# Turning an attention chunk to tokens by three transposes and an add on VectorE, in place of a float32 matmul with a constant

## The chip, the cores and the metric

The kernel runs on one core of one Trainium2 chip. The metric is the device time of one execution in microseconds (us), lower is better; three runs of the kernel before are given, and their median counts. The engines are named as in the profile: PE (TensorE, matmuls), PEld (its weight loads, which overlap PE), DVE (VectorE), ACT (ScalarE), POOL (GpSimd) and SP (SyncE, here the queue of DMAs).

## What is computed

Two layers on a batch of 4 images of 384 channels and 48 x 48 pixels, all in float32. The first layer is a depthwise 7 x 7 convolution with batch norm, a layer norm, and attention with 8 heads of 48 over the 2304 pixels of an image, to whose queries the convolution's result is added; then a projection and a residual. The second layer is a depthwise convolution, a layer norm, and a two-layer MLP with a global response norm. Only the attention is touched here:

```python
q = q + local_q
attn = jax.nn.softmax(jnp.einsum('bhnd,bhmd->bhnm', q, k) * scale, axis=-1)
out = jnp.einsum('bhnm,bhmd->bhnd', attn, v)
out = out.transpose(0, 2, 1, 3).reshape(B, N, C)
```

## The kernel before

The program is a row of stages, each a block of its own with one instruction stream written by hand for each engine: convolution, q/k/v, attention (`attend_stage`), projection, convolution, MLP. The change is in `attend_stage` alone.

Attention goes over 32 heads (4 images x 8). A head has 6 chunks of 384 queries; a chunk takes 9 steps, and a step handles 256 keys, so that a head is 54 steps. Matmul operands are split into a rounded high part and a low part. In step n the engines do this, each in the order written, and each waits on semaphores for what it needs:

- PE: four matmuls of scores into one half of the double buffer `ps_s` (L995, function `scores`); two matmuls of the next head's row maxima into `ps_m` (L977, `maxima`); at some steps `combine` (L1017); then four matmuls of step n - 4 that add e_hi and e_lo times v into `ps_o` (L1009, `products`).
- ACT: the exponential from `ps_s` into `e_full` (L883), and the rounded part `e_hi` of the step before (L852). Neither waits for `maxima`. After a chunk's last product `take_out` copies `ps_o` to `o_t` (L858).
- DVE: the maximum over `ps_m` (L915); at odd steps the low part `e_lo` of step n - 2 (L908); at some steps `normalise` (L930, L933).
- POOL: the low part `e_lo` of the even steps (L842), as soon as `e_hi` of that step is there.

`ps_m` has no second buffer: `maxima` of a step waits until DVE has reduced that of the step before. From step 12 of a head on, the maxima are of the head after it; in steps 0 to 11 they finish the head's own. In the last head there are none from step 12 on.

What the change touches is the end of a chunk. `v` carries 96 columns for a head (two halves of 48, whose sum is wanted) and a column of ones, so `o_t` holds 97 rows: two halves and the sum of the exponentials, by 384 queries. `combine` (L1017) multiplies each third of `o_t` with a constant `comb` (97 x 49, made once on POOL) that adds the halves and turns the result to tokens, in float32: three matmuls, which the chip runs as six passes. `normalise` (L930, L933) then takes the reciprocal of the sums and multiplies, reading `ps_x` in PSUM, into `o_tok`, which SP stores.

```python
COMB_AT = {PAIRS * c + PAIRS - 1 + LAG + 2: c for c in range(NCH)}
```

With PAIRS = 9 and LAG = 4 this is steps 14, 23, 32, 41 and 50 of a head and step 5 of the next: an odd combine at 5, 23 and 41, where DVE also has an `e_lo`, and an even one at 14, 32 and 50. There are 192 combines.

Of the kernel before, what the change touches and what calls it, by code (L numbers as in the profile page):

```python
# [16 lines left out]
P = 128  # L17
CT = C // P
HEADS, HD = 8, 48
CHUNK = 384  # L20
NCH = N // CHUNK
# [19 lines left out]
def f32(ap):  # L41

    return ap.bitcast(F32)
# [28 lines left out]
def at_least(eng, sem, count):  # L72

    if not isinstance(count, int) or count > 0:
        eng.wait_ge(sem, count)
# [577 lines left out]
def attend_stage(nc, ident, q_in, k_in, v_in, out, nb=B):  # L653
# [11 lines left out]
    ROW = 2 * HD  # L665
# [15 lines left out]
    with ExitStack() as ctx:  # L681
        def sb(name, shape, dt=F32):
            return ctx.enter_context(nc.sbuf_tensor(f"a_{name}", shape, dt))

        def psum(name, shape):
            return ctx.enter_context(nc.psum_tensor(f"a_{name}", shape, F32))

        def sem(name):
            return ctx.enter_context(nc.semaphore(f"a_{name}"))
# [8 lines left out]
        o_t = sb("o_t", [ROW + 1, 2, CHUNK])  # L698
        r_sum = sb("r_sum", [P, 2, 3])
        o_tok = sb("o_tok", [P, 2, 3, HD])  # L700
        mx_part = sb("mx_part", [P, 2, QT, NCH])
        mx = sb("mx", [P, 2, QT])
        mx_row = sb("mx_row", [HQ, 2, P])
        comb = sb("comb", [ROW + 1, HD + 1])

        ps_s = psum("ps_s", [P, 2, 2, 512])
        ps_o = psum("ps_o", [P, 512])
# [1 line left out]
        ps_x = psum("ps_x", [P, 512])  # L709

        q_k_hi_in, k_lo_in, v_in_sem = sem("q_k_hi_in"), sem("k_lo_in"), sem("v_arrived")
        made_pool, made_dve, made_k_lo = sem("made_pool"), sem("made_dve"), sem("made_k_lo")
        mx_done = [sem("mx_done_even"), sem("mx_done_odd")]
        mx_red = [sem("mx_red_even"), sem("mx_red_odd")]
        mx_fin = sem("mx_fin")
# [3 lines left out]
        o_done, o_out, comb_done, r_made, o_made, stored = (sem("o_done"), sem("o_out"), sem("comb_done"),  # L719
                                                            sem("r_made"), sem("o_made"), sem("stored"))  # L720
# [15 lines left out]
        def slot(par, n):  # L736

            return (par * STEPS + n) % SLOTS
# [5 lines left out]
        def bodies(body, eng):  # L744

            body(-1, 1, main=False, prev=False, nxt=True)
            body(0, 0, main=True, prev=False, nxt=True)
            for h in range(1, NHEAD - 1):
                body(h, h % 2, main=True, prev=True, nxt=True)
            body(NHEAD - 1, 1, main=True, prev=True, nxt=False)  # L750
            body(NHEAD, 0, main=False, prev=True, nxt=False)

        def max_bank(h, u):

            if isinstance(h, int) and h == 0 and u < AHEAD and u % 3:
                return ps_s[:, u % 3 - 1, :, 0:CHUNK]
            return ps_m[:, :, 0:CHUNK]

        def max_unit(h, par, n, main, nxt):

            if n >= MAX_FROM and nxt:
                return h + 1, 1 - par, n - MAX_FROM
            if n < MAX_FROM and main:
                return h, par, n + STEPS - MAX_FROM
            return None
# [55 lines left out]
        @block.gpsimd  # L821
        def _(pool):
            for g in range(2):
                pool.memset(f32(k_lo[32:64, g]), 0.0).then_inc(made_k_lo, 1)
                pool.memset(f32(k_lo[96:128, g]), 0.0).then_inc(made_k_lo, 1)
                pool.wait_ge(made_k_lo, g * 2 + 2)
            pool.memset(comb[:], 0.0).then_inc(made_pool, 1)
            pool.wait_ge(made_pool, 1)

            pool.affine_select(out=comb[:, 0:HD], in_=comb[:, 0:HD], compare_op=ALU.not_equal, fill=1.0, base=0,  # L830
                               pattern=[[-1, HD]], channel_multiplier=1).then_inc(made_pool, 1)
            pool.wait_ge(made_pool, 2)
            pool.affine_select(out=comb[:], in_=comb[:], compare_op=ALU.not_equal, fill=1.0, base=-HD,
                               pattern=[[-1, HD + 1]], channel_multiplier=1).then_inc(made_pool, 1)

            def body(h, par, main, prev, nxt):
                for n in range(STEPS):
                    if main and n in ON_POOL:
                        pool.wait_ge(e_hi_made, h * STEPS + n + 1)
                        at_least(pool, o_done, h * STEPS + n - SLOTS + 1)  # L840
                        e = slot(par, n)
                        pool.tensor_tensor(e_lo[:, e], e_full[:, e], f32(e_hi[:, e]), ALU.subtract).then_inc(lo_pool, 1)  # L842

            bodies(body, pool)
# [51 lines left out]
        @block.vector  # L896
        def _(dve):
            dve.memset(f32(v[:, :, :, ROW:ROW + 1]), 1.0).then_inc(made_dve, 1)
            for g in range(2):
                dve.memset(f32(q[32:64, g]), 0.0).then_inc(made_dve, 1)  # L900
                dve.memset(f32(k_hi[32:64, g]), 1.0).then_inc(made_dve, 1)
                dve.memset(f32(k_hi[96:128, g]), 1.0).then_inc(made_dve, 1)

            def lo_of(h, par, n):
                dve.wait_ge(e_hi_made, h * STEPS + n + 1)
                at_least(dve, o_done, h * STEPS + n - SLOTS + 1)
                e = slot(par, n)
                dve.tensor_tensor(e_lo[:, e], e_full[:, e], f32(e_hi[:, e]), ALU.subtract).then_inc(lo_dve, 1)  # L908

            def maxima(h, par, u):  # L910
                t, pair = divmod(u, NCH // 2)
                if u == 0:
                    at_least(dve, mx_fin, (h - 1) * 2)
                dve.wait_ge(mx_done[u % 2], h * HALF + u // 2 + 1)
                dve.tensor_reduce(mx_part[:, par, t, 2 * pair:2 * pair + 2], max_bank(h, u), AX.X,  # L915
                                  ALU.max).then_inc(mx_red[u % 2], 1)

            def fold(h, par, half):

                tiles = slice(half * HQ, (half + 1) * HQ)  # L920
                for odd in range(2):
                    dve.wait_ge(mx_red[odd], h * HALF + ((half + 1) * HALF + 1 - odd) // 2)
                at_least(dve, row_turned, (h - 1) * 2)
                dve.tensor_reduce(mx[:, par, tiles], mx_part[:, par, tiles], AX.X, ALU.max).then_inc(mx_fin, 1)

            def normalise(h, c):
                dve.wait_ge(comb_done, h * NCH + c + 1)
                at_least(dve, o_made, h * NCH + c - 1)
                sums = ps_x[:, 0:3 * (HD + 1)].rearrange("p (t d) -> p t d", d=HD + 1)
                dve.reciprocal(r_sum[:, c % 2, :].unsqueeze(2), sums[:, :, HD:HD + 1]).then_inc(r_made, 1)  # L930
                dve.wait_ge(r_made, h * NCH + c + 1)
                at_least(dve, stored, (h * NCH + c - 1) * 16)
                dve.tensor_tensor(o_tok[:, c % 2], sums[:, :, 0:HD],  # L933
                                  r_sum[:, c % 2, :].unsqueeze(2).to_broadcast([P, 3, HD]), ALU.mult).then_inc(o_made, 1)

            def body(h, par, main, prev, nxt):
                for n in range(STEPS):
                    unit = max_unit(h, par, n, main, nxt)
                    if unit is not None:
                        maxima(*unit)  # L940
                    if prev and n < 2 and n - 2 + STEPS in ON_DVE:
                        lo_of(h - 1, 1 - par, n - 2 + STEPS)
                    if main and n >= 2 and n - 2 in ON_DVE:
                        lo_of(h, par, n - 2)
                    if main and n in COMB_AT:
                        normalise(h, COMB_AT[n])
                    if prev and n + STEPS in COMB_AT:
                        normalise(h - 1, COMB_AT[n + STEPS])
                    if nxt and n == FOLD_0_AT:
                        fold(h + 1, 1 - par, 0)  # L950
                    if main and n == FOLD_1_AT:
                        fold(h, par, 1)

            bodies(body, dve)

        @block.tensor
        def _(pe):
            pe.wait_ge(made_pool, 3)
            pe.wait_ge(made_dve, MADE)
            pe.wait_ge(made_k_lo, 4)  # L960
            free = [None]
# [51 lines left out]
            def combine(h, c):  # L1013
                take_ps_x(o_made, h * NCH + c + 1)
                pe.wait_ge(o_out, h * NCH + c + 1)
                for t in range(3):
                    last = pe.matmul(ps_x[:, t * (HD + 1):(t + 1) * (HD + 1)], o_t[:, c % 2, t * P:(t + 1) * P],  # L1017
                                     comb[:], start=True, stop=True)
                last.then_inc(comb_done, 1)

            def turn(h, par, half):
# [632 lines left out]
```

## Time and profile before

| | us |
|---|---|
| median of three runs | 5624.83 |
| lowest and highest of them | 5623.9, 5631.85 |
| span of the profiled execution | 5616.7 |
| PE busy in the span | 5384.7 (96%) |
| ACT, DVE, POOL busy | 3918.6, 3777.4, 2102.2 |

The profile is of one execution; its span runs from the first to the last instruction, and the rest of a run's time lies around it. Attention takes the stretch from about 830 to 4053 us. A busy PE in this profile means that a matmul was under way; matmuls overlap each other, so a matmul's own duration is longer than the distance to the next. In the timeline a row is one instruction or several alike that follow each other: start, duration, engine, line, operation, output and inputs, count, and in brackets the idle time before it with what ended it.

### The profile page before, as it was taken

To read this page: it belongs to the slowest core of one execution; us is meant where nothing else is said; L and a number is where in the kernel's file an instruction comes from. 1 tells how busy PE (TensorE), PEld (TensorE's weight loads), DVE (VectorE), ACT (ScalarE), POOL (GpSimd) and SP (SyncE) were. 2 spreads that over 40 slices of the span, in tenths; PEclk is the share of its full clock that TensorE was granted. 3 is DMA by queue.
4 is the path that set the end of the run, shared out by engine and by line. 5 is a ranking of instruction groups with operands and counts; after the bars stand their busy time and mean duration, and the time that the engine had idled before them with its cause. 6 is when DMAs were issued, how large, how long until landed. Compare 5 with 4: busy or idle time off the path is not lost. (4 is left out here: it accounts for less than half of the span.)

```text
span 5616.7 us, 88790 instructions
## 1 busy us (share of the span) xinstructions
PE 5384.7 (96%) x31248; PEld 5133.8 (91%) x31248; DVE 3777.4 (67%) x5933; ACT 3918.6 (70%) x5629; POOL 2102.2 (37%) x1028
## 2 busy tenths in 40 slices
PE   7889989999999999999999999999897889999999
PEld 7879978999999999999999999999897878989898
DVE  4456657777777777777777777777554545655555
ACT  6755537888888888888888888888726754434353
POOL 0013324666666666666666666666500000000000
PEclk9999988999999999999999999999999999999999
DMA  4467852213131131312213122131185431111111
GB/s 133 126 175 252 263 193 49 36 31 56 31 56 31 35 52 30 56 31 39 48 31 56 31 43 44 31 56 31 31 274 145 127 75 30 52 34 47 39 39 47
DMA packets 516709, 419.25 MB, mean 75 GB/s; under 512 B 342896, under 2 KB 497200, under 8 KB 506672
## 3 DMA queue, kind: packets, MB, share of 16 engines
q1 hardware_dynamic: 488432, 379.21, 28.6%
q10 hardware_dynamic: 27840, 34.37, 1.8%
q8 instruction: 255, 4.18, 0.3%
q14 instruction: 182, 1.49, 0.1%
HBM read 252.72 MB, written 160.43 MB: 74 GB/s over the span
## 5 line engine op out<-in xcount | busy, mean ns | idle before, releaser
L842 POOL TENSOR_TENSOR a_e_lo<-a_e_full,a_e_hi 128x768 fp32r<-128x768 f32 x864 | 1942.4, 2248 | 1290.0 <-ACT a_e_hi L852 1290.0
L915 DVE TENSOR_REDUCE a_mx_part<-a_ps_m 128x2 f32<-128x768 f32 x1700 | 1627.7, 957 | 731.2 <-PE a_ps_m L977 717.9
L883 ACT ACTIVATE a_e_full<-a_ps_s 128x768 f32<-128x768 f32 x1728 | 1405.2, 813 | 462.9 <-PE a_ps_s L995 462.9
L852 ACT ACTIVATE a_e_hi<-a_e_full 128x768 fp32r<-128x768 f32 x1728 | 1450.3, 839 | 0.0
L995 PE MATMUL a_ps_s<-a_q,a_k_hi 113*128 113x384 f32 x3456 | 1170.6, 339 | 1.7 <-DVE a_mx_part L915 1.7
L995 PE MATMUL a_ps_s<-a_q,a_k_lo 113*128 113x384 f32 x3456 | 1167.8, 338 | 0.0
L1009 PE MATMUL a_ps_o<-a_e_hi,a_v 128*97 128x384 f32 x3456 | 916.2, 346 | 5.1 <-ACT a_o_t L858 3.8
L977 PE MATMUL a_ps_m<-a_k_hi,a_q 112*128 112x384 f32 x3400 | 881.3, 340 | 28.1 <-DMA a_q<-q_lo 27.4
L1009 PE MATMUL a_ps_o<-a_e_lo,a_v 128*97 128x384 f32 x3456 | 882.1, 336 | 0.0
L908 DVE TENSOR_TENSOR a_e_lo<-a_e_full,a_e_hi 128x768 fp32r<-128x768 f32 x864 | 825.0, 955 | 36.6 <-ACT a_e_hi L852 36.6
L995 PEld LDWEIGHTS a_ps_s<-a_q,a_k_hi 113*128 113x128 f32 x3456 | 650.0, 188 | 22.6 <-issue 2.2
L977 PEld LDWEIGHTS a_ps_m<-a_k_hi,a_q 112*128 112x128 f32 x3400 | 625.7, 190 | 36.2 <-issue 27.7
L995 PEld LDWEIGHTS a_ps_s<-a_q,a_k_lo 113*128 113x128 f32 x3456 | 653.9, 189 | 0.0
L1009 PEld LDWEIGHTS a_ps_o<-a_e_lo,a_v 128*97 128x97 f32 x3456 | 560.1, 162 | 43.1
L1009 PEld LDWEIGHTS a_ps_o<-a_e_hi,a_v 128*97 128x97 f32 x3456 | 530.2, 163 | 69.9 <-ACT a_o_t L858 38.6
L1345 ACT ACTIVATE m_h_hi<-m_hid 128x384 fp32r<-128x384 f32 x288 | 150.8, 525 | 328.4 <-DVE m_hid L1453 164.2
L250 DVE TENSOR_TENSOR c_x_lo<-c_x_raw,c_x_hi 128x288 fp32r<-128x288 f32 x192 | 135.3, 704 | 336.3 <-ACT c_x_hi L223 326.9
L1331 ACT ACTIVATE m_hid<-m_ps_h,m_par 128x384 f32<-128x384 f32 x288 | 165.2, 581 | 242.4 <-PE m_ps_h L1537 239.8
L1556 PE MATMUL m_ps_y<-m_h_hi,w_hi 128*128 128x384 f32 x864 | 302.7, 350 | 22.1 <-ACT m_h_hi L1345 9.1
L294 PE MATMUL c_acc<-c_x_hi,c_band_hi 128*128 128x336 f32 x1152 | 225.4, 332 | 101.2 <-issue 64.9
L208 ACT ACTIVATE c_res<-c_acc,c_shift,c_scale 128x336 f32<-128x336 f32 x192 | 190.3, 991 | 164.7 <-PE c_acc L294 164.3
L294 PEld LDWEIGHTS c_acc<-c_x_hi,c_band_hi 128*128 128x128 f32 x1152 | 182.2, 191 | 131.9 <-issue 116.8
(147 smaller groups left out, 7227.7 us busy)
## 6 DMA issues: line engine op xcount, KB each, us to landing
local<-c_res ACTq DMA_DIRECT2D x192, 168.0 KB, 2.3
v<-n_v SPq DMA_DIRECT2D x24, 1152.0 KB, 6.3
a_v<-v SPq DMA_DIRECT2D x32, 864.0 KB, 14.7
a_k_hi<-k_hi SPq DMA_DIRECT2D x63, 432.0 KB, 6.4
a_k_lo<-k_lo SPq DMA_DIRECT2D x63, 432.0 KB, 15.8
c_band_raw<-in_taps SPq DMA_DIRECT2D x768, 24.0 KB, 2.0
c_x_raw<-in_x_conv SPq DMA_DIRECT2D x96, 144.0 KB, 2.2
n_xc<-in_x SPq DMA_DIRECT2D x24, 576.0 KB, 6.4
```

What stands on the lines that cost most here:

```text
L208: act.activation(res[:, k].rearrange("p b r w -> p w r b"), acc[:, k, 0:nb * (RB + 1) * WB].rearrange("p (w r b) -> p w r b", r=RB + 1, b= ...
L294: last = pe.matmul(acc[:, k, 0:nb * (RB + 1) * WB], mat[:, k, (1 - o) * 3 + 2 - e].rearrange("p c s -> p (c s)"), x[:, k, e:e + WB, o:o + ...
L842: pool.tensor_tensor(e_lo[:, e], e_full[:, e], f32(e_hi[:, e]), ALU.subtract).then_inc(lo_pool, 1)
L852: act.activation(e_hi[:, slot(par, n)], e_full[:, slot(par, n)], ACT.Copy).then_inc(e_hi_made, 1)
L883: act.activation(e_full[:, slot(par, n)], ps_s[:, n % 2, :, 0:CHUNK], ACT.Exp, scale=float(HD) ** -0.5).then_inc(e_made, 1)
L908: dve.tensor_tensor(e_lo[:, e], e_full[:, e], f32(e_hi[:, e]), ALU.subtract).then_inc(lo_dve, 1)
L915: dve.tensor_reduce(mx_part[:, par, t, 2 * pair:2 * pair + 2], max_bank(h, u), AX.X, ALU.max).then_inc(mx_red[u % 2], 1)
L977: last = pe.matmul(bank[:, half], q[0:MROW, par, t * P:(t + 1) * P], k_hi[0:MROW, par, k0:k0 + CHUNK], start=True, stop=True)
L995: last = pe.matmul(ps_s[:, n % 2, t, 0:CHUNK], part[0:MROW + 1, par, keys], q[0:MROW + 1, par, cols], start=part is k_hi, stop=part is k_lo)
L1009: last = pe.matmul(ps_o[0:ROW + 1, 0:CHUNK], v[:, par, 2 * r + t, 0:ROW + 1], part[:, slot(par, n), t], start=r == 0 and j == 0 and t == 0 ...
L1331: act.activation(hid[:, f, c * CHUNK:(c + 1) * CHUNK], ps_h[:, f % 3, 0:CHUNK], ACT.Gelu, bias=par[:, 0, f:f + 1]).then_inc(h_made, 1)
L1556: last = pe.matmul(ps_y[:, m, 0:CHUNK], wp[:, f, m * P:(m + 1) * P], hp[:, n % 2], start=f == 0 and j == 0, stop=f == FT - 1 and j == 2)
```

## The change

`combine` turns each third of `o_t` (97 x 128) by a transpose with the identity that the kernel already has, instead of multiplying it with `comb`. The two halves then stand side by side in `ps_x`, and `normalise` adds them on DVE: a copy of one half to `o_sum` in SBUF, an add of the other half from PSUM, and the multiply, which now reads both its inputs from SBUF. The constant and its semaphore go.

```diff
-        comb = sb("comb", [ROW + 1, HD + 1])
+        o_sum = sb("o_sum", [P, 3, HD])
...
-            pool.memset(comb[:], 0.0).then_inc(made_pool, 1)
...
-            pool.affine_select(out=comb[:, 0:HD], in_=comb[:, 0:HD], compare_op=ALU.not_equal, fill=1.0, base=0,
-                               pattern=[[-1, HD]], channel_multiplier=1).then_inc(made_pool, 1)
...
             def normalise(h, c):
                 dve.wait_ge(comb_done, h * NCH + c + 1)
                 at_least(dve, o_made, h * NCH + c - 1)
-                sums = ps_x[:, 0:3 * (HD + 1)].rearrange("p (t d) -> p t d", d=HD + 1)
-                dve.reciprocal(r_sum[:, c % 2, :].unsqueeze(2), sums[:, :, HD:HD + 1]).then_inc(r_made, 1)
-                dve.wait_ge(r_made, h * NCH + c + 1)
+                turned = ps_x[:, 0:3 * (ROW + 1)].rearrange("p (t d) -> p t d", d=ROW + 1)
+                dve.reciprocal(r_sum[:, c % 2, :].unsqueeze(2), turned[:, :, ROW:ROW + 1]).then_inc(r_made, 1)
+                dve.tensor_copy(o_sum[:], turned[:, :, HD:ROW]).then_inc(r_made, 1)
+                dve.wait_ge(r_made, (h * NCH + c) * 3 + 2)
+                dve.tensor_tensor(o_sum[:], turned[:, :, 0:HD], o_sum[:], ALU.add).then_inc(r_made, 1)
+                dve.wait_ge(r_made, (h * NCH + c) * 3 + 3)
                 at_least(dve, stored, (h * NCH + c - 1) * 16)
-                dve.tensor_tensor(o_tok[:, c % 2], sums[:, :, 0:HD],
+                dve.tensor_tensor(o_tok[:, c % 2], o_sum[:],
                                   r_sum[:, c % 2, :].unsqueeze(2).to_broadcast([P, 3, HD]), ALU.mult).then_inc(o_made, 1)
...
-            pe.wait_ge(made_pool, 3)
...
                 for t in range(3):
-                    last = pe.matmul(ps_x[:, t * (HD + 1):(t + 1) * (HD + 1)], o_t[:, c % 2, t * P:(t + 1) * P],
-                                     comb[:], start=True, stop=True)
+                    last = pe.transpose(ps_x[:, t * (ROW + 1):(t + 1) * (ROW + 1)], o_t[:, c % 2, t * P:(t + 1) * P],
+                                        ident[0:ROW + 1, 0:ROW + 1])
```

On DVE, at an odd combine of the first head (step 23), the order of the kernel before is this; an x2 is the maximum of an even step and of the odd step after it.

```order
L915 TENSOR_REDUCE a_mx_part<-a_ps_m 128x2 x2
L908 TENSOR_TENSOR a_e_lo<-a_e_full,a_e_hi 128x768
L930 RECIPROCAL a_r_sum<-a_ps_x 128x3
L933 TENSOR_TENSOR a_o_tok<-a_ps_x,a_r_sum 128x144
L915 TENSOR_REDUCE a_mx_part<-a_ps_m 128x2 x2
```

After these, DVE goes on to the maximum of the next step. The same place on DVE in the changed kernel (its lines have moved up by some):

```order
L906 TENSOR_REDUCE a_mx_part<-a_ps_m 128x2 x2
L899 TENSOR_TENSOR a_e_lo<-a_e_full,a_e_hi 128x768
L921 RECIPROCAL a_r_sum<-a_ps_x 128x3
L922 COPY a_o_sum<-a_ps_x 128x144
L924 TENSOR_TENSOR a_o_sum<-a_ps_x,a_o_sum 128x144
L927 TENSOR_TENSOR a_o_tok<-a_o_sum,a_r_sum 128x144
L906 TENSOR_REDUCE a_mx_part<-a_ps_m 128x2 x2
```

Two instructions came in between the reciprocal and the multiply, and the multiply's first input moved from PSUM to SBUF; the order is otherwise the same. On PE the same step reads, before:

```order
L977 MATMUL a_ps_m<-a_k_hi,a_q 128x384 x2
L1017 MATMUL a_ps_x<-a_comb,a_o_t 128x49 x3
L1009 MATMUL a_ps_o<-a_e_hi,a_v 97x384 x2
L1009 MATMUL a_ps_o<-a_e_lo,a_v 97x384 x2
L995 MATMUL a_ps_s<-a_q,a_k_hi 128x384
```

And now:

```order
L970 MATMUL a_ps_m<-a_k_hi,a_q 128x384 x2
L1010 MATMUL a_ps_x<-ident,a_o_t 128x97 x3
L1002 MATMUL a_ps_o<-a_e_hi,a_v 97x384 x2
L1002 MATMUL a_ps_o<-a_e_lo,a_v 97x384 x2
L988 MATMUL a_ps_s<-a_q,a_k_hi 128x384
```

The three instructions keep their place between the maxima and the products; they are transposes with 97 columns now.

## Rows read from the trace of the kernel before

**Rows 1.** Busy time by engine (count), granted clock, DMA share; attention, 900 to 4000 us.

```profile
900.00:4000.00 3100.00, 3098.63 (x17961) 2972.79 (x17960) 2368.07 (x2945) 2654.85 (x3611) 1894.91 (x840) 1.00 0.23 40
```

**Rows 2.** Groups by line, 820 to 4060 us: count, busy us, mean ns, idle before.

```profile
L842 POOL TENSOR_TENSOR a_e_lo<-a_e_full,a_e_hi 128x768 fp32r<-128x768 f32 x864 | 1942.4, 2248 | 1290.0 <-ACT a_e_hi L852 1290.0
...
L977 PE MATMUL a_ps_m<-a_k_hi,a_q 112*128 112x384 f32 x3400 | 881.3, 340 | 28.1 <-DMA a_q<-q_lo 27.4 <-DVE a_mx_part L915 0.7
L908 DVE TENSOR_TENSOR a_e_lo<-a_e_full,a_e_hi 128x768 fp32r<-128x768 f32 x864 | 825.0, 955 | 36.6 <-ACT a_e_hi L852 36.6
...
L933 DVE TENSOR_TENSOR a_o_tok<-a_ps_x,a_r_sum 128x144 f32<-128x144 f32 x192 | 59.0, 307 | 6.6
```

**Rows 3.** Timeline of PE at an odd combine (thirteenth head, steps 23 and 25).

```profile
2105.78 0.52 PE L977 MATMUL a_ps_m<-a_k_hi,a_q 112*128 112x384 f32 x2
2106.13 0.77 PE L1017 MATMUL a_ps_x<-a_comb,a_o_t 97*128 97x49 f32 x6
...
2107.13 0.52 PE L1009 MATMUL a_ps_o<-a_e_lo,a_v 128*97 128x384 f32 x2
...
2109.97 0.52 PE L977 MATMUL a_ps_m<-a_k_hi,a_q 112*128 112x384 f32 x2
2110.32 0.52 PE L1009 MATMUL a_ps_o<-a_e_hi,a_v 128*97 128x384 f32 x2
2110.67 0.51 PE L1009 MATMUL a_ps_o<-a_e_lo,a_v 128*97 128x384 f32 x2
```

**Rows 4.** Timeline of DVE over the same steps, 23 to 26.

```profile
2107.21 0.95 DVE L908 TENSOR_TENSOR a_e_lo<-a_e_full,a_e_hi 128x768 fp32r<-128x768 f32 x1
2108.08 0.17 DVE L930 RECIPROCAL a_r_sum<-a_ps_x 128x3 f32<-128x3 f32 x1
2108.28 0.31 DVE L933 TENSOR_TENSOR a_o_tok<-a_ps_x,a_r_sum 128x144 f32<-128x144 f32 x1
2108.75 0.96 DVE L915 TENSOR_REDUCE a_mx_part<-a_ps_m 128x2 f32<-128x768 f32 x1 [0.16 <-PE a_ps_m L977]
2110.52 0.96 DVE L915 TENSOR_REDUCE a_mx_part<-a_ps_m 128x2 f32<-128x768 f32 x1 [0.81 <-PE a_ps_m L977]
2111.39 0.95 DVE L908 TENSOR_TENSOR a_e_lo<-a_e_full,a_e_hi 128x768 fp32r<-128x768 f32 x1
2112.28 0.96 DVE L915 TENSOR_REDUCE a_mx_part<-a_ps_m 128x2 f32<-128x768 f32 x1
```

**Rows 5.** Timeline of POOL over the same steps.

```profile
2107.60 2.26 POOL L842 TENSOR_TENSOR a_e_lo<-a_e_full,a_e_hi 128x768 fp32r<-128x768 f32 x1 [1.39 <-ACT a_e_hi L852]
2111.79 2.27 POOL L842 TENSOR_TENSOR a_e_lo<-a_e_full,a_e_hi 128x768 fp32r<-128x768 f32 x1 [1.92 <-ACT a_e_hi L852]
```

**Rows 6.** Timeline of PE at three 128 x 128 transposes in the MLP.

```profile
4850.73 0.68 PE L1537 MATMUL m_ps_h<-m_x_lo,w_hi 128*128 128x384 f32 x3
4851.25 0.49 PE L1516 MATMUL m_ps_ln<-ident,m_hid 128*128 128x128 f32 x3
...
4852.10 0.70 PE L1537 MATMUL m_ps_h<-m_x_hi,w_lo 128*128 128x384 f32 x3
```

**Rows 7.** Timeline of POOL and DVE in the last head, without row maxima.

```profile
4003.65 1.86 POOL L842 TENSOR_TENSOR a_e_lo<-a_e_full,a_e_hi 128x768 fp32r<-128x768 f32 x1 [1.63 <-ACT a_e_hi L852]
...
4005.04 1.28 DVE L908 TENSOR_TENSOR a_e_lo<-a_e_full,a_e_hi 128x768 fp32r<-128x768 f32 x1 [1.91 <-ACT a_e_hi L852]
```

**Rows 8.** Timeline in the first head, where PE waits for a maximum.

```profile
871.95 0.96 DVE L915 TENSOR_REDUCE a_mx_part<-a_ps_m 128x2 f32<-128x768 f32 x1 [0.77 <-PE a_ps_m L977]
...
873.41 0.34 PE L995 MATMUL a_ps_s<-a_q,a_k_hi 113*128 113x384 f32 x1
```

**Rows 9.** Timeline of POOL and DVE at an even combine (step 14).

```profile
2089.04 2.20 POOL L842 TENSOR_TENSOR a_e_lo<-a_e_full,a_e_hi 128x768 fp32r<-128x768 f32 x1 [1.31 <-ACT a_e_hi L852]
...
2090.48 0.17 DVE L930 RECIPROCAL a_r_sum<-a_ps_x 128x3 f32<-128x3 f32 x1
...
2092.01 0.96 DVE L915 TENSOR_REDUCE a_mx_part<-a_ps_m 128x2 f32<-128x768 f32 x1 [1.03 <-PE a_ps_m L977]
```

More of the change, by code:

```diff
@@ L711, in attend_stage @@
         q_k_hi_in, k_lo_in, v_in_sem = sem("q_k_hi_in"), sem("k_lo_in"), sem("v_arrived")
-        made_pool, made_dve, made_k_lo = sem("made_pool"), sem("made_dve"), sem("made_k_lo")
+        made_dve, made_k_lo = sem("made_dve"), sem("made_k_lo")
         mx_done = [sem("mx_done_even"), sem("mx_done_odd")]
@@ L826, in _ @@
                 pool.wait_ge(made_k_lo, g * 2 + 2)
-            pool.memset(comb[:], 0.0).then_inc(made_pool, 1)
-            pool.wait_ge(made_pool, 1)
-            pool.affine_select(out=comb[:, 0:HD], in_=comb[:, 0:HD], compare_op=ALU.not_equal, fill=1.0, base=0,
-                               pattern=[[-1, HD]], channel_multiplier=1).then_inc(made_pool, 1)
-            pool.wait_ge(made_pool, 2)
-            pool.affine_select(out=comb[:], in_=comb[:], compare_op=ALU.not_equal, fill=1.0, base=-HD,
-                               pattern=[[-1, HD + 1]], channel_multiplier=1).then_inc(made_pool, 1)
             def body(h, par, main, prev, nxt):
```

## The prediction

> **What bounds the kernel now.** I read the busy time of attention first. Over 3100 us of it PE is busy for 3098.6 at the full granted clock of 1.00, 2.4 GHz [rows 1]: PE sets the pace, and whatever makes it wait there is paid in full. The pace of a step is in PE's timeline: from the maxima of a step to the second pair of its products 0.70 us for four matmuls, so 0.175 each, and ten of them make a step of 1.75 [rows 3].
>
> Next I asked how much room the others have, at the place of the change. `ps_m` is single, so DVE's maximum of one step has to end before PE's maxima of the next. Where PE really waited for it, the group after the two maxima matmuls began 0.50 after the maximum's end (871.95 + 0.96 = 872.91 to 873.41) [rows 8]. At the usual pace DVE's maximum ends at 2108.75 + 0.96 = 2109.71, the group could begin at 2110.21, and it begins at 2110.32 [rows 3, 4]. **DVE has 0.1 us of room per step**, though it is idle for a quarter of the stretch [rows 1]: its idle time lies just before the maximum, where it waits for PE, and does not help.
>
> Last I read POOL against DVE, as both make an `e_lo` from two inputs in SBUF. In the last head POOL began at 4003.65 and took 1.86, to 4005.51; DVE's began at 4005.04 inside that and ended at 4006.32, 0.81 after POOL, with 1.28 in place of 0.95 [rows 4, 7]. So it did its work when POOL had ended. The other way round, at the usual pace DVE's begins at 2111.39 and POOL's at 2111.79, 0.40 later, and POOL's takes 2.27 in place of 1.86 [rows 4, 5, 7]. The means over attention, 2248 ns for POOL and 955 for DVE, say that DVE comes first nearly always [rows 2]. L933, with one input in PSUM and one in SBUF, ran at 2108.28 in its usual 0.31 while POOL was at work [rows 2, 4, 5]. The two engines thus exclude each other where DVE reads two SBUF inputs, and **DVE now wins each race by 0.40 us**. SBUF — State Buffer in the Trainium skill, section "Who interferes with whom", says the same: DVE with two SBUF inputs and a GpSimd instruction that reads SBUF lock each other out for the whole instruction, and the first one wins; this trace agrees.
>
> **The change part by part.**
>
> *PE.* From the maxima to the second products PE took 2107.13 - 2105.78 = 1.35 with the six passes, 0.70 without [rows 3]: they cost 0.65. Three 128 x 128 transposes in the MLP: 4852.10 - 4850.73 = 1.37, less six matmuls of 0.175 (1.05), is 0.32 [rows 3, 6]. At that price a combine gets 0.33 cheaper; if a transpose's time went with its 97 columns in place of 128, 0.24 and 0.41 cheaper. I take 0.33, since the weights loaded are 128 columns in both. 192 x 0.33 = 63 us would be the whole gain, were nothing else touched.
>
> *POOL's constant.* Three small instructions and PE's wait for them go, once; PE waits 27.4 us there for the loads of q [rows 2] and goes on waiting: nothing.
>
> *DVE.* The copy and the add come in, and the multiply changes its inputs. DVE starts an instruction without a wait 0.08 before the last one's end (2107.21 + 0.95 = 2108.16, and 2108.08), and 0.03 after it where it waits for it (2108.25, 2108.28) [rows 4]. The add and the multiply have L933's shape, 0.31. The copy has no row: between 0.17 (the reciprocal, three elements from PSUM) and 0.31 (L933, as many elements); I take 0.31, the nearer in size [rows 4]. At an **odd combine** from 2108.08 on: copy 2108.17 to 2108.48, add 2108.51 to 2108.82, multiply from 2108.85 (2108.71 with the short copy). The multiply now reads both inputs from SBUF, and POOL is at work until 2107.60 + 2.26 = 2109.86 [rows 5]. So it is held, and ends 0.15 later (144 of 768 elements of the 0.81), at 2110.01, whatever the copy costs. The next maximum runs from 2109.93 to 2110.89, and PE's next group begins at 2111.39 and not 2110.32: 1.07 later than now, **1.40 behind the new pace**, which the combine made 0.33 faster.
>
> [...]
>
> At an **even combine** there is no `e_lo` on DVE. The reciprocal is at 2090.48, the multiply at 2091.25, when POOL has just ended (2089.04 + 2.20 = 2091.24), the next maximum is possible at 2091.48, and PE, 0.33 earlier, asks for it at 2092.01 - 0.33 = 2091.68 [rows 9]. The cover is 0.20, and the 0.33 is kept. The store comes up to 1.7 later on SP; `o_tok` is double, and nobody waits.
>
> *What is late next.* In the odd step 25 PE's maxima come 1.40 late. ACT does not wait for them, nor does POOL, which needs `e_hi` alone; DVE's `e_lo` stands behind the maximum. Let P be POOL's start. At the usual pace DVE's `e_lo` starts at P - 0.40 and the next maximum at P + 0.49 (2112.28) [rows 4, 5]. With maxima late by D over 0.40, POOL is first: it holds until P + 1.86, DVE's `e_lo` ends at P + 2.67, the next maximum starts at P + 2.59. The pace wants it at P + 0.49 + D. It is 2.10 - D late, and less the room of 0.10 PE's maxima in step 27 wait **2.00 - D**. From 1.40 comes 0.60, then 1.40 again; both are over 0.40, so POOL stays first, and every two odd steps cost 2.00 us for ever, until something pushes one stall over 1.60 and the next under 0.40. The loss of order outlives its cause.
>
> *The sum.* A head has three odd combines and 27 odd steps; 31 heads have the row maxima that it takes. The gain is 6 x 0.33 = 2.0 a head. If the chain never breaks: 27 x 1.00 - 2.0 = 25 a head, 775 in all. If each chain dies at the next even combine, nine steps on, it has four odd steps: 3 x 4.0 - 2.0 = 10, 310 in all. An even combine moves the stalls (0.33 less on PE, some 0.57 more on DVE) but need not bring one under 0.40; a chain that broke is started again at the next odd combine. So I take two thirds of the way, 20 a head, 620 us. The profiled span of 5616.7 lies 8.1 under the median 5624.83; with the same 8.1 around it, 5616.7 + 8.1 + 620 = **6245 us**.
>
> **The rivals.**
>
> *The stall stays alone.* POOL might not profit from the late maxima, if ACT is late too. Then 3 x 1.40 - 2.0 = 2.2 a head, 68 us: 5693; with one follow-up of 0.60 each, 5749. For it: ACT is busy for 86% of the stretch [rows 1] and has not much to run ahead with. Against: nothing on ACT waits for `ps_m`. Chance 0.12.
>
> *The other side: DVE keeps its place, faster.* It decides whether the multiply is held by POOL. A 144-element instruction with both inputs in SBUF has no row. If it slips through, the next maximum runs from 2109.08 to 2110.04 and PE's group starts at 2110.54: 0.22 later than now on 93 odd combines, 0.33 earlier on 99 others, 20 - 33 = -12; with the short copy -25. So 5600 to 5613, and 5605 as its time. But the maxima are then still 0.55 (0.41) behind the pace, over the 0.40 at which the race is lost; it needs that too to come out better than the rows have it. Chance 0.10, of which 0.02 within the bound below.
>
> *PE's clock.* If the waits took the clock down to 1.2 GHz for long, it would pass 6430. In attention the granted clock is 1.00 [rows 1], but with no such waits in it. Chance 0.03.
>
> *The change does not do what it says*: transposes as dear as the six passes. Then the gain is nil and the multiply is held all the same: 2.0 a head, 62 us, over the forecast, still inside its range; it has no chance of its own.
>
> **How the numbers follow.** The forecast has 0.73, the other 0.02 lie between the cases. The range reaches from the lone stall, 5690, to the chain that never breaks, 6400, and 30 more for its 2.00: 5690 to 6430. That leaves out the faster case and the clock and what a misread constant may do. About 0.2%, 11 us, is what a measurement of this kernel can tell from no change. Faster 0.08, same 0.03, slower 0.89.
>
> **What would show it.** Right: three passes per combine, and 0.33 less to the next products; a multiply of over 1 us at odd combines and 0.31 at even ones; in odd steps POOL's `e_lo` before DVE's, at 1.86, and DVE's `e_lo` far over 0.95; PE idle for DVE's maximum, some 650 us in all; odd steps by turns of about 2.4 and 3.2 us between even ones of 1.75. Wrong: a multiply of 0.31 everywhere, or POOL's `e_lo` still at 2.25, which leaves one of the rivals; a granted clock under 1.00 in attention the third.

## The result and the profile after

| | before | after |
|---|---|---|
| median of four runs, us | 5625.34 | 5935.09 |
| lowest and highest | 5623.9, 5631.85 | 5921.77, 5942.26 |
| mean granted clock of the profiled span | 0.984 | 0.985 |

The profiled run of the changed kernel took 5931.41 us, with a span of 5929.3.

The changed kernel is slower: 1.0545 times the time before, interval 1.053 to 1.056, or 310 us more. That lies in the range that was given, and at half of the 620 us that were forecast.

The windows view of attention after, with the columns of [rows 1]:

```profile
900.00:4000.00 3100.00, 2831.06 (x15815) 2613.38 (x15814) 2561.99 (x3020) 2412.36 (x3278) 1641.41 (x763) 1.00 0.22 37
```

PE was busy without a break before; now 268.9 of 3100 us are missing, at the same granted clock of 1.00. What it waits for stands in the waits view, attention, 850 to 4360 us (engine, line, what it waited for: total us, times, longest):

```profile
PEld a_ps_m L970 <- DVE a_mx_part L906: 418.1, 385, 1.8
PE a_ps_m L970 <- DVE a_mx_part L906: 291.3, 346, 1.5
```

Before these were a few us at most, 0.7 for PE [rows 2]. The weight load waits first, so its 418 us hold more of each stall than the 291 of the matmuls; the 310 us lost and the 75 saved (below) make 385, between the two. The groups by line over the whole execution show the other side, and answer to [rows 2]:

```profile
L833 POOL TENSOR_TENSOR a_e_lo<-a_e_full,a_e_hi 128x768 fp32r<-128x768 f32 x864 | 1853.2, 2145 | 1689.1 <-ACT a_e_hi L843 1689.1
...
L899 DVE TENSOR_TENSOR a_e_lo<-a_e_full,a_e_hi 128x768 fp32r<-128x768 f32 x864 | 1084.3, 1255 | 31.1 <-ACT a_e_hi L843 31.1
```

POOL's mean falls from 2248 to 2145 ns, DVE's rises from 955 to 1255: POOL now wins some of the races that DVE had won. Instruction by instruction, DVE's `e_lo` takes over 1.05 us in 283 of 864 cases, and before in 15, all in the last head.

An odd combine shows how. The timeline of PE in the thirteenth head, steps 23, 25 and 27 (start, duration; compare [rows 3]):

```profile
2229.02 0.52 PE L970 MATMUL a_ps_m<-a_k_hi,a_q 112*128 112x384 f32 x2
2229.37 0.41 PE L1010 MATMUL a_ps_x<-ident,a_o_t 97*128 97x97 f32 x3
2229.57 0.57 PE L1002 MATMUL a_ps_o<-a_e_hi,a_v 128*97 128x384 f32 x2
2229.98 0.52 PE L1002 MATMUL a_ps_o<-a_e_lo,a_v 128*97 128x384 f32 x2
...
2234.19 0.62 PE L970 MATMUL a_ps_m<-a_k_hi,a_q 112*128 112x384 f32 x2 [1.24 <-DVE a_mx_part L906]
...
2238.18 0.61 PE L970 MATMUL a_ps_m<-a_k_hi,a_q 112*128 112x384 f32 x2 [0.23 <-DVE a_mx_part L906]
```

From the maxima to the second products it is 2229.98 - 2229.02 = 0.96, where it was 1.35: the three transposes cost 0.26 and save 0.39. In step 25 the maxima then wait for DVE. The timeline of DVE over the same steps, as [rows 4]:

```profile
2230.44 0.95 DVE L899 TENSOR_TENSOR a_e_lo<-a_e_full,a_e_hi 128x768 fp32r<-128x768 f32 x1
2231.31 0.17 DVE L921 RECIPROCAL a_r_sum<-a_ps_x 128x3 f32<-128x3 f32 x1
2231.40 0.28 DVE L922 COPY a_o_sum<-a_ps_x 128x144 f32<-128x144 f32 x1
2231.71 0.31 DVE L924 TENSOR_TENSOR a_o_sum<-a_ps_x,a_o_sum 128x144 f32<-128x144 f32 x1
2232.05 1.22 DVE L927 TENSOR_TENSOR a_o_tok<-a_o_sum,a_r_sum 128x144 f32<-128x144 f32 x1
2233.19 0.94 DVE L906 TENSOR_REDUCE a_mx_part<-a_ps_m 128x2 f32<-128x768 f32 x1
2234.85 0.96 DVE L906 TENSOR_REDUCE a_mx_part<-a_ps_m 128x2 f32<-128x768 f32 x1 [0.71 <-PE a_ps_m L970]
2235.72 1.54 DVE L899 TENSOR_TENSOR a_e_lo<-a_e_full,a_e_hi 128x768 fp32r<-128x768 f32 x1
2237.19 0.94 DVE L906 TENSOR_REDUCE a_mx_part<-a_ps_m 128x2 f32<-128x768 f32 x1
2238.84 0.96 DVE L906 TENSOR_REDUCE a_mx_part<-a_ps_m 128x2 f32<-128x768 f32 x1 [0.70 <-PE a_ps_m L970]
2239.71 2.57 DVE L899 TENSOR_TENSOR a_e_lo<-a_e_full,a_e_hi 128x768 fp32r<-128x768 f32 x1
```

And of POOL, as [rows 5]:

```profile
2230.84 2.26 POOL L833 TENSOR_TENSOR a_e_lo<-a_e_full,a_e_hi 128x768 fp32r<-128x768 f32 x1 [1.39 <-ACT a_e_hi L843]
2234.61 1.84 POOL L833 TENSOR_TENSOR a_e_lo<-a_e_full,a_e_hi 128x768 fp32r<-128x768 f32 x1 [1.50 <-ACT a_e_hi L843]
2239.61 1.85 POOL L833 TENSOR_TENSOR a_e_lo<-a_e_full,a_e_hi 128x768 fp32r<-128x768 f32 x1 [3.16 <-ACT a_e_hi L843]
```

The multiply (L927) starts while POOL is at work, until 2230.84 + 2.26 = 2233.10, and ends 0.17 after it. The copy and the add, each with an input from PSUM, are not held. The maximum of step 24 is thus late, PE with it, and so is the maximum of step 25. POOL's next `e_lo`, which needs only ACT, begins at 2234.61, before DVE's at 2235.72: POOL takes 1.84 now, DVE 1.54. At the next odd step POOL is first by 0.10 (2239.61 against 2239.71) and DVE's takes 2.57. That is the loss of order that outlives its cause. Call the odd steps that follow each other in the lost order a chain, and the length that the same step has in the kernel before its pace. In the median over 30 heads the odd steps 25, 27, 29 and 31 are 1.51, 0.49, 1.52 and 0.31 longer than their pace, and 7, 9, 11 and 13 the same within 0.01.

The chains do not run on, though. A head of 54 steps took 99.7 us before (31 heads, start to start). Now it takes one of three lengths: ten heads 106.9, fifteen 110.0, and six 112 to 115.

### The profile page after: what moved, and what is told of

It is laid out like the page before. It is cut to its first block and busy times, and to the rows that moved or that the text cites. A ratio compares the mean times of both kernels' runs of the same rounds, so it can differ in the third digit from the quotient of the medians.

```text
span 5929.3 us, 88017 instructions
## 1 busy us (share of the span) xinstructions
PE 5399.3 (91%) x30672; PEld 5033.6 (85%) x30672; DVE 4226.2 (71%) x6317; ACT 3919.2 (66%) x5629; POOL 2012.4 (34%) x1025
## 3 DMA queue, kind: packets, MB, share of 16 engines
q14 instruction: 185, 1.52, 0.1%
## 5 line engine op out<-in xcount | busy, mean ns | idle before, releaser
L833 POOL TENSOR_TENSOR a_e_lo<-a_e_full,a_e_hi 128x768 fp32r<-128x768 f32 x864 | 1853.2, 2145 | 1689.1 <-ACT a_e_hi L843 1689.1
L970 PE MATMUL a_ps_m<-a_k_hi,a_q 112*128 112x384 f32 x3400 | 919.9, 352 | 322.6 <-DVE a_mx_part L906 291.3
L899 DVE TENSOR_TENSOR a_e_lo<-a_e_full,a_e_hi 128x768 fp32r<-128x768 f32 x864 | 1084.3, 1255 | 31.1 <-ACT a_e_hi L843 31.1
L970 PEld LDWEIGHTS a_ps_m<-a_k_hi,a_q 112*128 112x128 f32 x3400 | 598.5, 190 | 450.5 <-DVE a_mx_part L906 420.5
L1431 DVE CUSTOM_DVE_ANT_0 m_junk<-m_hid 128x384 f32<-128x384 f32 x288 | 160.6, 557 | 208.1 <-ACT m_hid L1324 202.3
```

What stands on the lines that cost most here:

```text
L970: last = pe.matmul(bank[:, half], q[0:MROW, par, t * P:(t + 1) * P], k_hi[0:MROW, par, k0:k0 + CHUNK], start=True, stop=True)
```

## The experiments

Three theories stood against each other. **A**: the multiply is held by POOL, the order of the two `e_lo` flips, and that keeps itself going. **B**: the hold costs what it costs at 93 odd combines, and nothing follows. **C**: VectorE simply has too much work. On how a chain ends, **D** and **E** came later (the last but one). Each edit is against the changed kernel, unless it says otherwise.

**The sum in PSUM.** The add writes to free columns of `ps_x`, so that the multiply has one SBUF input.

```diff
-                dve.tensor_tensor(o_sum[:], turned[:, :, 0:HD], o_sum[:], ALU.add).then_inc(r_made, 1)
+                added = ps_x[:, 3 * (ROW + 1):3 * (ROW + 1) + 3 * HD].rearrange("p (t d) -> p t d", d=HD)
+                dve.tensor_tensor(added, turned[:, :, 0:HD], o_sum[:], ALU.add).then_inc(r_made, 1)
...
-                dve.tensor_tensor(o_tok[:, c % 2], o_sum[:],
+                dve.tensor_tensor(o_tok[:, c % 2], added,
```

> The changed kernel, but the add writes its sum to free columns of ps_x in PSUM, so that the multiply has one input in SBUF and one in PSUM. Theory A (the multiply is held by POOL, and beyond that the delay turns the order of the two e_lo round, which goes on by itself): the multiply takes 0.31 everywhere, but the maxima still come 0.22 later than before the change and 0.55 behind the new pace, over the 0.40 at which POOL gets first, so stalls of 0.5 and 1.5 by turns still follow each odd combine: ratio 1.04 to 1.08 to the kernel before. Theory B (the held multiply is the loss, one wait for each): the loss goes with the hold, 93 x 0.22 - 99 x 0.33 = -12 us, 0.998. Theory C (VectorE simply has too much to do): as the changed kernel, 1.05, but spread over all combines.

Measured: 6044.86 us, ratio 1.0753 (1.0734 to 1.0772), against 5619.26 before on the same chip: slower still. The hold is gone. The timeline of DVE at the same place, steps 24 to 28:

```profile
2273.25 0.31 DVE L928 TENSOR_TENSOR a_o_tok<-a_ps_x,a_r_sum 128x144 f32<-128x144 f32 x1
2273.47 0.95 DVE L906 TENSOR_REDUCE a_mx_part<-a_ps_m 128x2 f32<-128x768 f32 x1
2275.13 0.96 DVE L906 TENSOR_REDUCE a_mx_part<-a_ps_m 128x2 f32<-128x768 f32 x1 [0.71 <-PE a_ps_m L971]
2276.01 2.46 DVE L899 TENSOR_TENSOR a_e_lo<-a_e_full,a_e_hi 128x768 fp32r<-128x768 f32 x1
...
2280.92 1.64 DVE L899 TENSOR_TENSOR a_e_lo<-a_e_full,a_e_hi 128x768 fp32r<-128x768 f32 x1
```

The multiply takes 0.31, in all 192 cases, and the next `e_lo` of DVE takes 2.46: the race is lost without any hold. PE's timeline, the maxima of steps 25, 27, 29 and 31:

```profile
2274.47 0.62 PE L971 MATMUL a_ps_m<-a_k_hi,a_q 112*128 112x384 f32 x2 [0.34 <-DVE a_mx_part L906]
...
2279.39 0.62 PE L971 MATMUL a_ps_m<-a_k_hi,a_q 112*128 112x384 f32 x2 [1.15 <-DVE a_mx_part L906]
...
2283.48 0.62 PE L971 MATMUL a_ps_m<-a_k_hi,a_q 112*128 112x384 f32 x2 [0.31 <-DVE a_mx_part L906]
...
2288.41 0.62 PE L971 MATMUL a_ps_m<-a_k_hi,a_q 112*128 112x384 f32 x2 [1.16 <-DVE a_mx_part L906]
```

A small first wait of 0.34 is enough; then the waits go 1.15, 0.31, 1.16: nearly the pairs of the changed kernel (1.24 and 0.23), the small one first. DVE's `e_lo` is held in 447 of 864 cases. A chain lasts longer here than in the changed kernel: it passes the even combine and ends at the next odd one, behind which the step (7, 25 or 43) is mostly 2.0 to 2.3 over its pace; the odd combine after that starts a new one. So at nearly every odd step 15 or 16 of 31 heads are held. The hold is thus one way to start a chain and not the loss itself, and B falls.

**POOL second.** POOL's `e_lo` of a step waits until DVE's of the step before is done, so that the order cannot flip.

```diff
                         at_least(pool, o_done, h * STEPS + n - SLOTS + 1)
+                        at_least(pool, lo_dve, h * len(ON_DVE) + n // 2)
```

> The changed kernel, but POOL waits for VectorE's e_lo of the odd step before its own, so that VectorE is always first. The multiply is still held. Theory A: each of 93 odd combines costs its first stall of 1.40 alone, 93 x 1.07 - 99 x 0.33 = +67 us, 1.012, and no e_lo of VectorE takes over 1.0 us. Theory B: nothing changes, since the multiply is held as before, 1.054. Theory C: nothing changes, 1.05.

Measured: 5711.38 us, 1.016 (1.0141 to 1.0178). The work is all there, and 218 of the 310 us are gone. Timeline of DVE at the odd combine:

```profile
2142.19 1.50 DVE L928 TENSOR_TENSOR a_o_tok<-a_o_sum,a_r_sum 128x144 f32<-128x144 f32 x1
...
2146.15 0.95 DVE L900 TENSOR_TENSOR a_e_lo<-a_e_full,a_e_hi 128x768 fp32r<-128x768 f32 x1
```

The multiply is held for longer (1.50; POOL starts later), step 25 is 1.81 over its pace, and no step after it is: DVE's next `e_lo` takes 0.95. The sum closes: 3 x 1.81 x 31 = 168, less 192 x 0.39 = 75, is 93, and 92 were measured. What repeats itself is the order of the two engines, as A has it. C falls with it: DVE does the same work here.

**The transposes alone.** The copy and the add are left out (and with them the second half of the columns), and the multiply reads PSUM.

```diff
-                dve.tensor_copy(o_sum[:], turned[:, :, HD:ROW]).then_inc(r_made, 1)
...
-                dve.tensor_tensor(o_sum[:], turned[:, :, 0:HD], o_sum[:], ALU.add).then_inc(r_made, 1)
...
-                dve.tensor_tensor(o_tok[:, c % 2], o_sum[:],
+                dve.tensor_tensor(o_tok[:, c % 2], turned[:, :, 0:HD],
```

> The transposes alone: the second half of the columns is left out of the result, and VectorE does a reciprocal and a multiply from PSUM as before the change. All theories: PE's saving by itself, 192 x 0.33 = 63 us less, 0.989; if a transpose goes with its 97 columns, 192 x 0.41 = 79 less, 0.986. Theory A adds that no e_lo of VectorE is held, as VectorE is free 0.12 after PE's maxima at the latest, near its room of 0.1.

Measured: 5550.54 us, 0.9875 (0.9858 to 0.9891). A combine's step is 2.01 in place of 2.40, and step 25 is 0.07 over its pace: 3 x 0.07 x 31 less 75 is -69, measured -69. This is what PE's part is worth. In one place A missed: in the first head of the profiled run six `e_lo` of DVE are held, from step 3 on and so ahead of any combine, and that head is 6 us longer than the others.

**VectorE's work alone.** The kernel before with its six passes, a copy and an add beside them that nobody uses; the multiply reads PSUM as it did.

```diff
...
-                dve.wait_ge(r_made, h * NCH + c + 1)
+                dve.tensor_copy(o_sum[:], sums[:, :, 0:HD]).then_inc(r_made, 1)
+                dve.wait_ge(r_made, (h * NCH + c) * 3 + 2)
+                dve.tensor_tensor(o_sum[:], sums[:, :, 0:HD], o_sum[:], ALU.add).then_inc(r_made, 1)
+                dve.wait_ge(r_made, (h * NCH + c) * 3 + 3)
...
```

> The kernel before, with its six passes, and on VectorE a copy and an add of the same sizes between reciprocal and multiply, whose result is not used; the multiply reads PSUM. Theory A: the maxima of an odd combine come 0.22 late, under the 0.40 that would turn the order round, so 93 x 0.22 = +20 us, 1.004, and no e_lo of VectorE over 1.0 us. Theory B: the same. Theory C: VectorE has as much to do as in the changed kernel, so 1.03 to 1.05.

Measured: 5638.33 us, 1.0029 (1.0018 to 1.004). Step 25 is 0.20 over its pace, and DVE is still first at the next race: 3 x 0.20 x 31 = 19, and 19 were measured. (The first head again has four `e_lo` held, ahead of any combine.) The two instructions alone cost next to nothing here, against C; beside PE's faster combine (first kernel of this section) the same two are 0.39 later against PE, and the race is lost.

**VectorE's work, held.** The same with the multiply reading the sum in SBUF. The sum adds the same columns twice, so the result is twice the right one.

```diff
-                dve.tensor_tensor(o_tok[:, c % 2], sums[:, :, 0:HD],
+                dve.tensor_tensor(o_tok[:, c % 2], o_sum[:],
```

> The kernel before, with its six passes, a copy and an add of the same sizes on VectorE, and the multiply reading that sum in SBUF (the sum is twice the result, which is left so). So there is the hold without PE's saving. Theory A: the maxima of an odd combine come 1.07 late, over 0.40, and the chain goes on with stalls of 1.07 and 0.93: four to nine odd steps of 1.0 for each of 93 odd combines, +370 to +840 us, 1.066 to 1.15, more than the changed kernel. Theory B: 93 x 1.07 = +100 us, 1.018. Theory C: the change's loss and PE's saving on top, 1.065.

Measured: 6132.7 us, 1.0907 (1.0891 to 1.0923). The hold starts chains without any saving on PE too, and they run on: DVE's `e_lo` is held in 523 cases, heads take 114 to 123 us, though the multiply itself is held at 44 odd combines only. A chain begins with steps 25 and 27 1.1 and 0.9 over their pace, where the changed kernel has 1.51 and 0.49. Step 31 is 0.55 to 0.76 over, and DVE's `e_lo` at step 33 is held in all 16 heads with a chain there. Most chains end at the next odd combine, with step 25 1.6 to 1.7 over and step 27 0.3.

**All combines at even steps.** One step later for the three odd ones, where DVE has no `e_lo` in that step.

```diff
-COMB_AT = {PAIRS * c + PAIRS - 1 + LAG + 2: c for c in range(NCH)}
+COMB_AT = {PAIRS * c + PAIRS - 1 + LAG + 2 + c % 2: c for c in range(NCH)}
```

> The changed kernel, but the combine and the normalise of chunks 1, 3 and 5 stand one step later, so that all six of a head fall on even steps, where VectorE has no e_lo. Theory A: at steps 24, 42 and 6 the multiply comes at 2110.07 on the clock of the rows before, 0.2 after POOL is done, and is not held; at 14, 32 and 50 it is a tie (in the changed kernel 20 of 96 were held). PE's saving is kept: -63 us, 0.989, and up to 20 chains of 3.5 us on top, 1.00. Theory B: the same. Theory C: as the changed kernel, 1.05.

Measured: 5551.41 us, 0.9872 (0.9857 to 0.9886). Nothing of the change's work is undone; only its place. Timeline of DVE at step 24:

```profile
2081.93 0.31 DVE L924 TENSOR_TENSOR a_o_sum<-a_ps_x,a_o_sum 128x144 f32<-128x144 f32 x1
2082.27 0.34 DVE L927 TENSOR_TENSOR a_o_tok<-a_o_sum,a_r_sum 128x144 f32<-128x144 f32 x1
2082.65 0.96 DVE L906 TENSOR_REDUCE a_mx_part<-a_ps_m 128x2 f32<-128x768 f32 x1
```

The multiply stands at the end of POOL's `e_lo` (2080.17 + 2.26 = 2082.43) and takes 0.34; the maximum follows in time. From 900 us on PE waits for a maximum once, for 0.4 us, and the multiply is held in five of 192 cases.

**Even steps with the sum in PSUM**, both edits together.

> As the run with all combines on even steps, and the sum in PSUM, so that no multiply can be held. Theories A and B: no hold, no late maxima, the whole saving of PE: -63 us, 0.989. Theory C: 1.05.

Measured: 5550.45 us, 0.9871 (0.9854 to 0.9887): no difference from the one before. With the combine at an even step nothing is left of the hold to remove.

**POOL second with the sum in PSUM**, at the steps of the change.

> The changed kernel with the sum in PSUM (no multiply held) and POOL behind VectorE's e_lo (no order to lose), combines at their old steps. Theory A: only the 0.22 that VectorE is late at odd combines is left, 93 x 0.22 - 99 x 0.33 = -12 us, 0.998. Theory B: the same as the run with the sum in PSUM alone. Theory C: 1.05.

Measured: 5604.03 us, 0.9968 (0.9955 to 0.9981). No hold and no flip: step 25 is 0.61 over its pace and stands alone. 3 x 0.61 x 31 = 57, less 75, is -18; measured -19. So the two instructions cost 0.61 at an odd combine when PE comes 0.39 earlier (0.20 where it does not, as VectorE's work alone showed), and the hold 1.81 - 0.61 = 1.20 on top with POOL second (1.51 - 0.61 = 0.90 in the changed kernel, where POOL starts earlier).

**Two steps later.** The chains of the changed kernel mostly end at steps 13 and 31, one step before an even combine. At the same steps, whatever the combine does, ACT copies a finished chunk to `o_t`. Chunks 1 and 5 alone now combine two steps later, at 25 and 7, which turns the phase of the chain: the large stall, not the small one, falls on ACT's copy.

```diff
-COMB_AT = {PAIRS * c + PAIRS - 1 + LAG + 2: c for c in range(NCH)}
+COMB_AT = {PAIRS * c + PAIRS - 1 + LAG + 2 + (2 if c in (1, 5) else 0): c for c in range(NCH)}
```

> The changed kernel, but the combine and normalise of chunks 1 and 5 stand two steps later, on odd steps still (25, and 7 of the next head). In the changed kernel a chain begins with stalls of 1.5, 0.5, 1.5 and stands at the small one when it comes to the odd step with the copy of o_t on ScalarE (13, 31), which makes POOL 0.3 later too. Theory D (a chain ends at that step only because the small stall falls on it, and POOL's delay hands the race back to VectorE): two steps later the large stall falls on it, 1.5 is over 0.7, and the chain goes on: the e_lo that VectorE makes at steps 15 and 33 is held in nearly all heads, where it is in few of the changed kernel; 1.050 to 1.08. Theory E (an even combine ends a chain whatever the stall): each of these chains has three odd steps for four, 2 x 31 x 0.3 = 20 us less than the changed kernel, 1.051, and no e_lo held at steps 15 and 33 beyond it.

Measured: 5940.47 us, 1.0575 (1.0559 to 1.059). Timeline of PE in the thirteenth head, the maxima of steps 11 and 13:

```profile
2208.38 0.61 PE L970 MATMUL a_ps_m<-a_k_hi,a_q 112*128 112x384 f32 x2 [0.20 <-DVE a_mx_part L906]
...
2213.43 0.62 PE L970 MATMUL a_ps_m<-a_k_hi,a_q 112*128 112x384 f32 x2 [1.28 <-DVE a_mx_part L906]
```

And the two racers behind step 13, in the timelines of DVE and of POOL:

```profile
2214.97 1.55 DVE L899 TENSOR_TENSOR a_e_lo<-a_e_full,a_e_hi 128x768 fp32r<-128x768 f32 x1
...
2213.86 1.84 POOL L833 TENSOR_TENSOR a_e_lo<-a_e_full,a_e_hi 128x768 fp32r<-128x768 f32 x1 [2.16 <-ACT a_e_hi L843]
```

POOL is 1.11 ahead there, ACT's copy or not, and the chain goes on: DVE's `e_lo` is held once more, at step 15, in 31 heads (in the changed kernel in none), and at 33 in 23 (in 4). That is D, though at 33 not in nearly all heads. The chain's length hangs on which stall, large or small, meets the copy; the copy itself was moved in no run. It also tells why the sum in PSUM was slower: there step 31 is 1.2 to 1.3 over its pace in the 16 heads with a chain, and the `e_lo` at step 33 is held in all 16.

**Even steps, sum in PSUM and POOL second**, the three edits together.

> All six combines of a head on even steps, the sum in PSUM, and POOL's e_lo waiting for VectorE's: neither a multiply to be held nor an order to be lost. Theory A: as with the first two alone, 0.987, since there the order holds by itself; POOL's wait costs nothing, as it was locked out for that time anyway.

Measured: 5542.01 us, 0.9867 (0.985 to 0.9883), against 5618.05. The groups by line in attention:

```profile
L834 POOL TENSOR_TENSOR a_e_lo<-a_e_full,a_e_hi 128x768 fp32r<-128x768 f32 x864 | 1598.1, 1850 | 1558.6 <-DVE a_e_lo L900 1478.9 <-ACT a_e_hi L844 79.8
...
L900 DVE TENSOR_TENSOR a_e_lo<-a_e_full,a_e_hi 128x768 fp32r<-128x768 f32 x864 | 826.1, 956 | 30.2 <-ACT a_e_hi L844 30.2
...
L929 DVE TENSOR_TENSOR a_o_tok<-a_ps_x,a_r_sum 128x144 f32<-128x144 f32 x192 | 59.0, 307 | 6.7
```

Outside the last head no `e_lo` of DVE is held: the means are 1850, 956 and 307 ns. It is 76 us faster than the kernel before, the most of all, but its interval is not apart from those of the two other kernels with even steps (0.9857 to 0.9886). Moving the combine is the edit that matters.

## Why the prediction was right, and where it was wrong

*PE's part.* 0.33 a combine was taken, between 0.24 and 0.41; 0.39 was measured, so the transposes' time went nearly with their 97 columns. Over 192 combines 75 us, not 63. The transposes alone confirm it (-69).

*VectorE at an odd combine.* Right in its mechanism. The copy took 0.28, not 0.31, and it did not matter, as the text had it. The multiply was held and ended 0.17 after POOL (0.15 forecast). The first stall was 1.51, not 1.40; more than half of the difference is PE's larger saving. That DVE with two SBUF inputs waits for POOL's whole instruction, while the copy and the add pass, is as in the Trainium skill, SBUF — State Buffer, section "Who interferes with whom": the trace agrees, with 1.22 against 0.28 and 0.31.

*The flip.* Right: 2.00 - D gives 0.49 after 1.51, and 0.49 was measured, then 1.52. The rival that the stall stays alone is out, by the changed kernel itself. The rival that DVE keeps its place is out by the sum in PSUM: there the multiply does slip through, and the race is lost all the same.

*The chain's length: wrong.* The step that failed is "So I take two thirds of the way, 20 a head, 620 us", with the sentence ahead of it, that an even combine need not bring a stall under 0.40. No row was read for either end of it. What the runs showed in its place is three things.

First, ACT's copy to `o_t` stands at the steps 13 and 31, ahead of two of the three even combines, and delays the rounded part that POOL waits for. The first scores of steps 27 and 31 in the thirteenth head, in PE's timeline, and the race of step 31 in those of ACT, DVE and POOL:

```profile
2237.09 0.34 PE L988 MATMUL a_ps_s<-a_q,a_k_hi 113*128 113x384 f32 x1
...
2246.14 0.34 PE L988 MATMUL a_ps_s<-a_q,a_k_hi 113*128 113x384 f32 x1
```

```profile
2246.72 0.48 ACT L849 ACTIVATE a_o_t<-a_ps_o 97x384 f32<-97x384 f32 x1
...
2248.71 0.95 DVE L899 TENSOR_TENSOR a_e_lo<-a_e_full,a_e_hi 128x768 fp32r<-128x768 f32 x1
2248.72 2.65 POOL L833 TENSOR_TENSOR a_e_lo<-a_e_full,a_e_hi 128x768 fp32r<-128x768 f32 x1 [3.27 <-ACT a_e_hi L843]
```

At step 27, one pair of odd steps earlier and at the same small stall, POOL was ahead by 0.10; here DVE is ahead by 5 ns, and the chain is over. POOL starts 2248.72 - 2246.14 = 2.58 behind the step's first scores, where it was 2239.61 - 2237.09 = 2.52: ACT's copy costs it 0.06. The rest is DVE, which starts a little earlier. The race at these two places is a near tie in every head: over 61 of them the two starts lie between 45 ns with POOL first and 31 ns with DVE first. DVE won 37.

Second, of the 24 races that POOL won there, 20 ended their chain in the even combine itself. The timeline of DVE in the eleventh head, steps 13 to 15:

```profile
1995.53 2.63 DVE L899 TENSOR_TENSOR a_e_lo<-a_e_full,a_e_hi 128x768 fp32r<-128x768 f32 x1
...
1999.80 1.89 DVE L927 TENSOR_TENSOR a_o_tok<-a_o_sum,a_r_sum 128x144 f32<-128x144 f32 x1
...
2002.47 0.94 DVE L899 TENSOR_TENSOR a_e_lo<-a_e_full,a_e_hi 128x768 fp32r<-128x768 f32 x1
```

The even combine's multiply, which the text had clear of POOL, is now held as well (1.89), steps 15 and 16 are 1.42 and 1.66 over their pace, 3.1 together, and then DVE is first again, at 0.94. Four chains of 61, all at step 31, ran on to the next odd combine or beyond.

Third, the chain from step 41 has two stalls only (1.51 at step 43, 0.39 at 45) in 29 of 31 heads. Between them PE turns the next head's row of maxima (L1018). PE's timeline in the thirteenth head, step 44:

```profile
2272.26 0.51 PE L970 MATMUL a_ps_m<-a_k_hi,a_q 112*128 112x384 f32 x2
2272.61 0.27 PE L1018 MATMUL a_ps_x<-ident,a_mx 128*9 128x128 f32 x1
...
2273.06 0.51 PE L1002 MATMUL a_ps_o<-a_e_lo,a_v 128*97 128x384 f32 x2
```

From the maxima to the second products it is 0.80 there and not 0.70, so that PE comes to step 45 0.1 later and waits 0.39 in place of 0.49. DVE's `e_lo` then starts within 55 ns of POOL's in all heads, a near tie again, and DVE mostly wins it. POOL is not late here (2.52 behind the first scores). No run moved this work by itself.

The sum with these: a head whose ties DVE wins has 3.83 + 3.82 + 1.87 = 9.5 of stalls over the pace, less 2.37 saved by its six combines, so that it is 7.2 longer; measured 7.2 (106.9 against 99.7). 31 x 7.2 = 223, 20 ties that POOL won, at 3.1, are 62, and the four long chains add 24: 309 us, and 310 were measured. The text's own bound for chains that die at the next even combine was 10 a head, 310 us. That it fits so well is partly luck, since it counts four stalls for all three chains and a smaller saving, and no ties that POOL wins. The text had the way out of a chain right, one stall over 1.60 and the next under 0.40: with the sum in PSUM and with VectorE's work held it is the next odd combine that mostly brings it, which the text had not asked about.

## What to carry to other kernels

When two engines race for a shared resource once per step, write down by how much the winner wins, and ask what happens to the next race if that one is lost: with the sum in PSUM the lone stalls cost 57 us while the order was kept, and some 500 (426 lost and 75 of saving gone) where it could flip. Before putting a length on such a chain, read the timelines of the engine that feeds the racers (here ACT) and of the one that waits (here PE) over the whole period, not at one step. And before adding work to an engine with little room, look for the step at which it has room: the same instructions, with three of six combines one step later, turned 5.5% lost into 1.3% gained.

## What was not expected of the hardware

- Order decides by nanoseconds. Over the 61 near ties DVE took 0.95 whenever POOL's recorded start led by 15 ns or less, and 2.62 to 2.64 whenever it led by 17 or more: all or nothing, never shared. "Issue order, not op shape, decides who blocks", says the Trainium skill, SBUF — State Buffer, section "Who interferes with whom"; the rows agree but for those 15 ns, with a difference of 3.1 us a head behind it. The four runs of the changed kernel lie 20 us apart and those of each experiment 4 to 15; whether the ties make that difference no trace shows.
- Three 97-column transposes between other matmuls cost 0.26, and the three float32 products with 49 columns that they replace 0.65.
- A short instruction can be held for long: 144 elements that take 0.31 took 1.22 at most odd combines of the changed kernel, and up to 1.99 at an even one.
